# A graph layer on one core: the node layer's variance as a sum of squares on ScalarE instead of VectorE's statistics

## The chip, the cores and the metric

The kernel runs on one core of a Trainium2 chip. The metric is the device time of one execution in microseconds (us). Three runs of the kernel before took 723.09, 724.79 and 724.98 us; the median is 724.79 us.

The core has five instruction streams that run side by side and meet only at semaphores: PE (TensorE; its weight loads are listed apart, as PEld), DVE (VectorE), ACT (ScalarE), POOL (GpSimd) and SP (SyncE, which here issues nearly all DMAs). Each stream runs its instructions in the order in which they are written.

## The reference

One layer of a graph network over 128 graphs of 64 nodes with 128 features. Every ordered pair of nodes goes through a two-layer network; its results are summed with the adjacency as weights, and a second two-layer network works on each node.

```python
def _mlp(x, W1, b1, g, beta, W2, b2):
    h = x @ W1 + b1
    mu = jnp.mean(h, axis=-1, keepdims=True)
    var = jnp.var(h, axis=-1, keepdims=True)
    h = (h - mu) * jax.lax.rsqrt(var + LN_EPS) * g + beta
    h = jax.nn.gelu(h, approximate=False)
    return h @ W2 + b2

edge_out = _mlp(concat(slots_i, slots_j), We1, be1, ge, bge, We2, be2)
messages = jnp.einsum('bij,bijd->bid', adjacency * (1 - eye), edge_out)
delta = _mlp(concat(slots, messages), Wn1, bn1, gn, bgn, Wn2, bn2)
return slots + delta
```

The change concerns `var` of the second call, the node layer: 128 numbers per node, and 8192 nodes in all.

## The kernel before, in words

Four graphs are one *quad*, so there are 32 quads. A quad has 256 nodes, kept as two groups (a = 0, 1) of 128 nodes, one node per partition. Its 16384 pairs are worked on in 16 *units* u of 1024 columns. A unit goes down a chain of engines:

- PE multiplies a selector (`lsta`) by the rows of `gmov` into `up`, two matmuls a unit (L773). `up` has three buffers, so unit n waits until unit n - 3 has been read.
- DVE scales `up` into `z` (L646), one instruction a unit.
- ACT applies Gelu to `z`, giving `g` (L491).
- PE adds `g` up into `msg` with the adjacency weights, 64 matmuls for four units (L793). These four units make a *round*; the sums of one round are issued behind the matmuls of the next.

Into this stream of 16 units each engine weaves, at fixed unit numbers, the preparation of the next quads and the node layer of the quad before. Three pieces matter here.

*The node layer of quad k - 1*, during quad k. PE makes the hidden layer in `p` (L809, L810); DVE adds its bias behind u = 10, giving `hpre` (L619), and takes the variance behind u = 11: two BN_STATS (L624, L625) and, with the first guess of another square root (L571) between, two BN_AGGR (L628, L629), whose result is `mv`. `normalise` on POOL waits for `mv`, adds the epsilon (L402), raises to the power -1/2 (L404) and scales `hpre` to `n1` (L408). PE transposes `n1` at the next quad's start (L816), ACT applies Gelu (L485), PE makes the output (L822), DVE adds the residual (L636). The weights and biases are centred when the kernel starts, so that the mean of `hpre` over its features is zero; of `mv` only the variance is read.

*The edge products of quad k + 2*, also during quad k. PE computes them before unit 15 (L741, L743), ACT copies them to `ab` behind u = 11 (L459), and POOL splits them into a high and a low part (`split`, L328 and L330). On POOL `split(k + 2)` stands directly behind `normalise(k - 1)`. Behind it comes the next iteration's `newton` (L345 to L352).

*The loads.* SP waits for the split's second part and stores the products (L233); behind that, in SP's order, stand the loads of the *following* quad's second half: `gmov` for pair 1 (L244, L247) and `lsta` for pair 1 (L261, two DMAs). L244 also waits for the z of the last unit. Unit 8 of each quad, the first of the second half, waits on PE for these two loads (`g_in`, `l_in`).

Of the kernel before, what the change touches and what calls it, by code (L numbers as in the profile page):

```python
# [93 lines left out]
def build(nc, xw, w1_in, w2_in, const_in, select_in, out):  # L94
    ctx = ExitStack()
    with ctx:
# [70 lines left out]
        ms = sb("ms", [128, 2, GS])  # L167
        mT = sb("mT", [128, 2, 128])
        hpre = sb("hpre", [128, 2, D])
        stats = sb("stats", [128, 2, 6])  # L170
        mv = sb("mv", [128, 2, 2])
        vpe = sb("vpe", [128, 2])
        rstd = sb("rstd", [128, 2])
        n1 = sb("n1", [128, 2, D])
# [34 lines left out]

        ms_done = [sem(f"ms_done{n}") for n in range(2)]  # L210
        mT_full, mT_done = sem("mT_full"), sem("mT_done")
        h_full, h_read, stats_done, mv_done = sem("h_full"), sem("h_read"), sem("stats_done"), sem("mv_done")
        rstd_done, n1_done, n1T_full, g2_done = sem("rstd_done"), sem("n1_done"), sem("n1T_full"), sem("g2_done")
        y_full, out_done = sem("y_full"), sem("out_done")

# [100 lines left out]
        def _(pool):  # L316
# [81 lines left out]

            def normalise(k):

                pool.wait_ge(mv_done, k.count())
                nc.gpsimd.tensor_tensor(vpe[:], mv[:, :, 1], eps[:], ALU.add).then_inc(pool_rstd, 1)  # L402
                pool.wait_ge(pool_rstd, k.count())
                nc.gpsimd.tensor_tensor(rstd[:], vpe[:], minus_half[:], ALU.pow).then_inc(rstd_done, 1)  # L404
                pool.wait_ge(rstd_done, k.count())
                if (k - 1).exists():
                    pool.wait_ge(n1T_full, (k - 1).count())
                nc.gpsimd.tensor_tensor(n1[:], hpre[:], rstd[:].unsqueeze(2).to_broadcast([128, 2, D]),  # L408
                                        ALU.mult).then_inc(n1_done, 1)
# [36 lines left out]
        @block.scalar  # L446
        def _(act):
            def copy_abT(k):
                act.wait_ge(abT_full, k.count())
                if (k - 1).exists():  # L450
                    act.wait_ge(v_full, (k - 1).count())
                    act.wait_ge(sq_done, (k - 1).count())
                nc.scalar.activation(abT[:, 0], p[:, 0:256], ACT.Identity, bias=be1c_col[:])
                nc.scalar.copy(abT[:, 1], p[:, 256:512]).then_inc(abT_done, 1)

            def copy_ab(k, src):
                act.wait_ge(ab_full, k.count())
                act.wait_ge(lo_done, (k - 1).count())
                nc.scalar.copy(ab[:].rearrange("q a m f -> q (a m f)"), src).then_inc(ab_done, 1)  # L459

            def copy_rT(k):
                act.wait_ge(rT_full, k.count())
                if (k - 1).exists():
                    act.wait_ge(r_stored, (k - 1).count(16))
                src = (p[:, 256:384] if k.c else first_r).rearrange("q (pt tq p) -> q p tq pt", pt=8, tq=4)
                nc.scalar.copy(rT[:].rearrange("q p (tq pt) -> q p tq pt", tq=4), src).then_inc(rT_done, 1)

            def copy_messages(k, pair):
                act.wait_ge(sum_done, k.round_count(2 * pair + 1))
                if (k - 1).exists():  # L470
                    act.wait_ge(mT_full, (k - 1).count())
                    act.wait_ge(vb_done, (k - 1).count())
                nc.scalar.copy(ms[:, pair, 0:D + 1], msg[:, 0:D + 1]).then_inc(ms_done[pair], 1)  # L473

            def copy_mT(k):
                act.wait_ge(mT_full, k.count())
                if (k - 1).exists():
                    act.wait_ge(h_full, (k - 1).count())
                nc.scalar.copy(mT[:].rearrange("q a f -> q (a f)"), p[:, 0:256]).then_inc(mT_done, 1)  # L479

            def node_gelu(k):
                act.wait_ge(n1T_full, k.count())
                if (k - 1).exists():
                    act.wait_ge(y_full, (k - 1).count())
                nc.scalar.activation(g2T[:].rearrange("q a f -> q (a f)"), p[:, 0:256], ACT.Gelu,  # L485
                                     bias=w2[:, BGN_C:BGN_C + 1], scale=w2[:, GN_C:GN_C + 1]).then_inc(g2_done, 1)

            def edge_gelu(k, u):
                act.wait_ge(z_done, k.unit_count(u))
                slot = u % Z_RING  # L490
                nc.scalar.activation(g[:, slot, :, 0:D], z[:, slot], ACT.Gelu).then_inc(g_done, 1)  # L491

            def lsta_constants(n):
                nc.scalar.copy(lsta[n][:], select[:].unsqueeze(1).to_broadcast([128, 2, 16 * N])).then_inc(lsta_const, 1)

            def gmov_constants(n):
                nc.scalar.copy(gmov[n][K_S:128], gconst[K_S:128].rearrange("q t f -> q (t f)").unsqueeze(1)
                               .to_broadcast([32, 4, 4 * D])).then_inc(gmov_const, 1)

            act.wait_ge(zero_done, 1)  # L500
            nc.scalar.activation(warm[:, 0:1], zero[:], ACT.Gelu)
            nc.scalar.copy(wsel[1][:].rearrange("q t s -> q (t s)"),
                           zero[:].to_broadcast([128, UNITS * TILES * SLOT])).then_inc(wsel_zero, 1)
            act.wait_ge(centred, 1)
            copy_abT(Quad(0))
            act.wait_ge(ab_full, 1)
            nc.scalar.copy(ab_hl[:, :, :, 0], first_ab[0].rearrange("q (a m f) -> q a m f", a=2, m=2)).then_inc(hi_done, 1)
            act.wait_ge(select_loaded, 16)
            lsta_constants(0)
            copy_abT(Quad(1))  # L510
            copy_rT(Quad(0))
            act.wait_ge(rT_done, 1)
            nc.scalar.dma_start(store_r[0].rearrange("p q e -> q p e"), rT[:]).then_inc(r_stored, 16)
            act.wait_ge(s_done, 1)
            nc.scalar.dma_start(store_s[0].rearrange("a c q j -> q (a c) j"),
                                s_hl[:].bitcast(F32).rearrange("q a c j -> q (a c) j")).then_inc(s_stored, 16)
            copy_ab(Quad(1), first_ab[1])
            act.wait_ge(gconst_done, 1)
            gmov_constants(0)
            lsta_constants(1)  # L520
            gmov_constants(1)
            act.wait_ge(w2_loaded, 16)

            def iteration(k):
                for u in range(UNITS):
                    if u == 7:
                        if (k + 1).exists():
                            act.wait_ge(rT_full, (k + 1).count())
                        if (k - 1).exists():
                            copy_mT(k - 1)  # L530
                        if (k + 1).exists():
                            copy_rT(k + 1)
                    if u == 15 and (k - 1).exists():
                        node_gelu(k - 1)
                    if k.exists():
                        if u == 0 and k.c == 0:
                            act.wait_ge(ones_done, 1)
                        edge_gelu(k, u)
                    if u == 1 and (k + 2).exists():
                        copy_abT(k + 2)  # L540
                    if u == 3 and (k - 1).exists():
                        copy_messages(k - 1, 1)
                    if u == 10 and k.exists():
                        copy_messages(k, 0)
                    if u == 11 and (k + 2).exists():
                        copy_ab(k + 2, p[:])

            schedule(iteration)

        @block.vector  # L550
        def _(dve):
# [62 lines left out]
            def node_sum(k):  # L614
                dve.wait_ge(h_full, k.count())
                dve.wait_ge(vb_done, k.count())
                if (k - 1).exists():
                    dve.wait_ge(n1_done, (k - 1).count())
                nc.vector.tensor_tensor(hpre[:].rearrange("q a f -> q (a f)"), p[:, 0:256],  # L619
                                        vb[:].rearrange("q a f -> q (a f)"), ALU.add).then_inc(h_read, 1)  # L620

            def node_stats(k):
                dve.wait_ge(h_read, k.count())
                nc.vector.bn_stats(stats[:, 0], hpre[:, 0])  # L624
                nc.vector.bn_stats(stats[:, 1], hpre[:, 1]).then_inc(stats_done, 1)  # L625

            def node_mean(k):
                nc.vector.bn_aggr(mv[:, 0], stats[:, 0])  # L628
                nc.vector.bn_aggr(mv[:, 1], stats[:, 1]).then_inc(mv_done, 1)  # L629

            def finish(k):
                dve.wait_ge(y_full, k.count())
# [70 lines left out]
            def iteration(k):  # L703
                for u in range(UNITS):
# [8 lines left out]
                    if u == 10:  # L713
# [3 lines left out]
                            node_sum(k - 1)  # L717
                        if (k + 2).exists():
                            variance(k + 2)
                    if u == 11:  # L720
                        if (k - 1).exists():
                            node_stats(k - 1)
                        if (k + 2).exists():
                            first_guess(k + 2)
                        if (k - 1).exists():
                            dve.wait_ge(stats_done, (k - 1).count())
                            node_mean(k - 1)

            schedule(iteration)

# [258 lines left out]
```

## Time and profile before

| | |
|---|---|
| median of three runs | 724.79 us |
| the profiled execution | 723.63 us, of which the span is 721.5 us |
| PE busy | 683.1 us, 95% of the span |
| PEld busy | 551.2 us, 76% |
| DVE busy | 654.1 us, 91% |
| ACT busy | 603.7 us, 84% |
| POOL busy | 463.3 us, 64% |
| granted TensorE clock | 0.99 |

Busy time of an engine is the time in which it had an instruction under way; a DVE at 91% is thus idle 9% of the span, wherever that lies. The bracket at the end of a timeline row gives the idle time of the engine ahead of that instruction and what ended it; "issue" there means that the engine waited for nothing that the profile can name, which includes DMA landings that it does not tie to the instruction. The chain that ended last runs over PE for 86% of the span.

### The profile page before, as it was taken

What the parts mean: (1) busy time and instruction counts of PE and PEld (TensorE: products, weight loads), DVE (VectorE), ACT (ScalarE), POOL (GpSimd) and SP (SyncE); (2) the same over time, 40 slices, a digit from 0 to 9 for tenths busy, and PEclk for the clock granted to TensorE, in tenths of its full rate; (3) what the DMA queues carried; (4) which work ended last, traced back from release to release, by engine and by line L of the source; (5) the groups of instructions that cost most, each with busy time, mean ns of one, the idle gap of its engine ahead of it and who ended that gap; (6) DMA issues with size and microseconds to landing.
All of it is one profiled execution on the core that took longest, in us unless ns stands there. A gap on an engine that the chain in (4) does not pass through costs nothing.

```text
span 721.5 us, 25750 instructions
## 1 busy us (share of the span) xinstructions
PE 683.1 (95%) x10924; PEld 551.2 (76%) x10924; DVE 654.1 (91%) x817; ACT 603.7 (84%) x775; POOL 463.3 (64%) x825
## 2 busy tenths in 40 slices
PE   4699999999999999999999999999999999999995
PEld 3487777888888788878888778878887788878773
DVE  6499889999999999999999989999999999999993
ACT  5688798888889888889888879888888988888993
POOL 2736678666667766667866667866666776666612
PEclk9799999999999999999999999999999999999998
DMA  6866886776787776788677678777678867766720
GB/s 212 187 143 148 170 185 148 160 158 159 167 192 173 159 155 155 154 181 188 158 159 160 148 168 186 165 160 158 157 152 191 180 154 162 159 149 143 159 64 15
DMA packets 176306, 114.39 MB, mean 159 GB/s; under 512 B 54848, under 2 KB 165440, under 8 KB 176192
## 3 DMA queue, kind: packets, MB, share of 16 engines
q1 hardware_dynamic: 174624, 112.43, 70.1%
q8 instruction: 86, 1.41, 0.9%
q10 hardware_dynamic: 1568, 0.33, 0.2%
q14 instruction: 28, 0.23, 0.1%
HBM read 81.27 MB, written 31.46 MB: 156 GB/s over the span
## 4 chain that ended last, share of the span: by engine, by line
PE 86%; DVE 7%; DMA 3%; issue 2%; ACT 1%; SPq 0%; POOL 0%; POOLq 0%; DVEq 0%
PE up L773 35%; PE msg L793 31%; DVE z L646 5%; PE p L754 3%; PE p L736 2%; PE p L737 2%; PE p L822 2%; PE p L809 2%; PE p L810 2%; PE p L743 2%; PE p L741 2%; PE p L816 2%; PE p L802 1%; DMA xin<-in_xw 1%; DMA store_r<-rT 1%
## 5 line engine op out<-in xcount | busy, mean ns | idle before, releaser
L646 DVE TENSOR_TENSOR z<-up,rwa 128x1024 f32<-128x1024 f32 x512 | 595.7, 1216 | 42.5 <-PE up L773 39.1
L491 ACT ACTIVATE g<-z 128x1024 f32<-128x1024 f32 x512 | 527.5, 1060 | 40.7 <-DVE z L646 32.9
L773 PE MATMUL up<-gmov,lsta 114*128 114x512 f32 x1024 | 309.7, 424 | 13.7 <-issue 9.3
L793 PEld LDWEIGHTS msg<-g,wsel 128*32 128x32 f32 x8192 | 217.5, 110 | 46.3 <-issue 45.0
L793 PE MATMUL msg<-g,wsel 128*32 128x129 f32 x8192 | 252.3, 275 | 0.3 <-ACT g L491 0.3
L773 PEld LDWEIGHTS up<-gmov,lsta 114*128 114x128 f32 x1024 | 182.6, 196 | 62.4 <-issue 28.9
L402 POOL TENSOR_TENSOR vpe<-mv,eps 128x2 f32<-128x2 f32 x32 | 6.2, 195 | 143.9 <-DVE mv L629 143.9
L459 ACT COPY ab<-p 128x512 f32<-128x512 f32 x30 | 17.6, 586 | 36.8 <-PE p L743 36.8
L346 POOL TENSOR_TENSOR nt<-nt,ve 128x128 f32<-128x128 f32 x93 | 42.9, 461 | 7.3
L345 POOL TENSOR_TENSOR nt<-y 128x128 f32<-128x128 f32 x93 | 37.2, 400 | 8.5 <-DVE y L571 3.6
L347 POOL TENSOR_TENSOR nt<-newton_c,nt 128x128 f32<-128x128 f32 x93 | 37.3, 401 | 7.3
L330 POOL TENSOR_TENSOR ab_hl<-ab,ab_hl 128x512 fp32r<-128x512 f32 x31 | 40.1, 1292 | 2.5
L321 POOL TENSOR_TENSOR sq<-abT 128x512 f32<-128x512 f32 x31 | 32.3, 1042 | 13.8 <-DVE gconst L689 13.8
L328 POOL CAST ab_hl<-ab 128x512 fp32r<-128x512 f32 x31 | 19.0, 612 | 33.5 <-ACT ab L459 33.5
L378 POOL TENSOR_TENSOR wsel<-xin,const 128x512 f32<-128x512 f32 x32 | 35.7, 1116 | 0.0
L473 ACT COPY ms<-msg 128x129 f32<-128x129 f32 x64 | 17.1, 267 | 20.7 <-PE msg L793 20.7
L350 POOL TENSOR_TENSOR y<-y,nt 128x128 f32<-128x128 f32 x62 | 28.5, 460 | 4.9
L736 PE MATMUL p<-xin,w1c 128*128 128x256 f32 x64 | 22.7, 437 | 9.0 <-DVE w_ab L659 5.8
L387 POOL TENSOR_TENSOR vb<-v_r,ms 128x256 f32<-128x256 f32 x32 | 19.7, 616 | 14.1 <-ACT ms L473 14.1
L365 POOL TENSOR_TENSOR s_hl<-ve,r 128x128 fp32r<-128x128 f32 x62 | 27.4, 463 | 0.0
L369 POOL TENSOR_TENSOR s_hl<-std,s_hl 128x256 fp32r<-128x256 f32 x31 | 23.0, 743 | 4.5
L809 PE MATMUL p<-wc,mT 128*128 128x128 f32 x128 | 24.8, 274 | 0.6 <-ACT mT L479 0.6
(116 smaller groups left out, 684.1 us busy)
## 6 DMA issues: line engine op xcount, KB each, us to landing
gmov<-store_ab SPq DMA_DIRECT2D x64, 512.0 KB, 5.8
xin<-in_xw SPq DMA_DIRECT2D x32, 576.0 KB, 7.4
store_ab<-ab_hl SPq DMA_DIRECT2D x32, 512.0 KB, 3.5
gmov<-store_ab SPq DMA_DIRECT2D x64, 256.0 KB, 6.5
lsta<-store_s SPq DMA_DIRECT2D x128, 64.0 KB
store_s<-s_hl SPq DMA_DIRECT2D x31, 256.0 KB, 4.0
out_x<-outs SPq DMA_DIRECT2D x32, 128.0 KB, 3.9
rwa<-store_r SPq DMA_DIRECT2D x32, 64.0 KB, 1.8
```

Of the source, the lines that this page charges most:

```text
L321: nc.gpsimd.tensor_tensor(sq[:], abT[:], abT[:], ALU.mult).then_inc(sq_done, 1)
L330: nc.gpsimd.tensor_tensor(ab_hl[:, :, :, 1], ab[:], ab_hl[:, :, :, 0].bitcast(F32), ALU.subtract).then_inc(lo_done, 1)
L345: step(nc.gpsimd.tensor_tensor(nt[:, 0], y[:], y[:], ALU.mult))
L346: step(nc.gpsimd.tensor_tensor(nt[:, 1], nt[:, 0], ve[:], ALU.mult))
L347: step(nc.gpsimd.tensor_tensor(nt[:, 0], newton_c[:, n:n + 1].unsqueeze(2).to_broadcast([128, 2, N]), nt[:, 1], ALU.subtract))
L378: nc.gpsimd.tensor_tensor(wsel[k.ring(2)][:, :, 0:4].rearrange("q (a t) p -> q a t p", a=2), w.unsqueeze(3).to_broadcast([128, 2, 64, 4]), ...
L491: nc.scalar.activation(g[:, slot, :, 0:D], z[:, slot], ACT.Gelu).then_inc(g_done, 1)
L646: nc.vector.tensor_tensor(z[:, u % Z_RING], up[k.unit(u) % U_RING][:], rv.unsqueeze(2).to_broadcast([128, TILES, D]), ALU.mult).then_inc(z ...
L736: nc.tensor.matmul(p[:, 0:256], w1c[:, 0], xT, start=True, stop=True)
L773: last = nc.tensor.matmul(up[n % U_RING][:, 4 * par:4 * par + 4, :].rearrange("q t f -> q (t f)"), selector[:, h], gmov[pair][0:K_ROWS, 2 ...
L793: last = nc.tensor.matmul(msg[32 * c:32 * c + 32, 0:D + 1], ws[:, at0:at0 + 32], g[:, u % Z_RING, tile, 0:D + 1], start=(u % 8 == 0 and tl ...
L809: nc.tensor.matmul(o, mT[:, a], wc[:], start=True, stop=False)
```

## The change

The two BN_STATS and two BN_AGGR of DVE go. In their place ACT issues, behind the Gelu of u = 11 and ahead of the copy of `ab`, two activations with the function Square over `hpre`, one for each group of nodes. The scale is the root of 1/128, and each activation also writes the sum along its row, so that `var` holds the mean of the squares. `normalise` on POOL waits for `var_done` from ACT instead of `mv_done` from DVE.

```diff
+        hsq = sb("hsq", [128, 2, D])
+        var = sb("var", [128, 2])
...
             def normalise(k):
 
-                pool.wait_ge(mv_done, k.count())
-                nc.gpsimd.tensor_tensor(vpe[:], mv[:, :, 1], eps[:], ALU.add).then_inc(pool_rstd, 1)
+                pool.wait_ge(var_done, k.count())
+                nc.gpsimd.tensor_tensor(vpe[:], var[:], eps[:], ALU.add).then_inc(pool_rstd, 1)
...
+            def node_variance(k):
+
+                act.wait_ge(h_read, k.count())
+                if (k - 1).exists():
+                    act.wait_ge(pool_rstd, (k - 1).count())
+                for a in range(2):
+                    last = nc.scalar.activation(hsq[:, a], hpre[:, a], ACT.Square, scale=D ** -0.5,
+                                                accum_out=var[:, a:a + 1])
+                last.then_inc(var_done, 1)
...
+                    if u == 11 and (k - 1).exists():
+                        node_variance(k - 1)
                     if u == 11 and (k + 2).exists():
                         copy_ab(k + 2, p[:])
...
-            def node_stats(k):
-                dve.wait_ge(h_read, k.count())
-                nc.vector.bn_stats(stats[:, 0], hpre[:, 0])
-                nc.vector.bn_stats(stats[:, 1], hpre[:, 1]).then_inc(stats_done, 1)
-
-            def node_mean(k):
-                nc.vector.bn_aggr(mv[:, 0], stats[:, 0])
-                nc.vector.bn_aggr(mv[:, 1], stats[:, 1]).then_inc(mv_done, 1)
...
-                    if u == 11:
-                        if (k - 1).exists():
-                            node_stats(k - 1)
-                        if (k + 2).exists():
-                            first_guess(k + 2)
-                        if (k - 1).exists():
-                            dve.wait_ge(stats_done, (k - 1).count())
-                            node_mean(k - 1)
+                    if u == 11 and (k + 2).exists():
+                        first_guess(k + 2)
```

ACT, units 7 to 14 of one quad, before. `g<-z` is the Gelu of a unit, `ms<-msg` a copy of message sums, `ab<-p` the copy of the edge products.

```order
L491 ACTIVATE g<-z 128x8x128 [waits z_done] x4
L473 COPY ms<-msg 128x129 [waits vb_done,mT_full,sum_done]
L491 ACTIVATE g<-z 128x8x128 [waits z_done]
L459 COPY ab<-p 128x512 [waits lo_done,ab_full]
L491 ACTIVATE g<-z 128x8x128 [waits z_done] x3
```

The same place in the changed kernel, where the Gelu has line 501:

```order
L501 ACTIVATE g<-z 128x8x128 [waits z_done] x4
L473 COPY ms<-msg 128x129 [waits vb_done,mT_full,sum_done]
L501 ACTIVATE g<-z 128x8x128 [waits z_done]
L494 ACTIVATE hsq,var<-hpre 128x128 [waits pool_rstd,h_read]
L494 ACTIVATE hsq,var<-hpre 128x128
L459 COPY ab<-p 128x512 [waits lo_done,ab_full]
L501 ACTIVATE g<-z 128x8x128 [waits z_done] x3
```

The two Squares (`hsq,var<-hpre`) stand between the Gelu of unit 11 and the copy of `ab`; nothing else on ACT has moved.

DVE, units 10 to 15 of one quad, before. `hpre<-p,vb` is the node layer's sum, `y<-ve` the first guess.

```order
L619 TENSOR_TENSOR hpre<-p,vb 128x256 [waits vb_done,n1_done,h_full,v_full]
L565 TENSOR_SCALAR ve<-p 128x128 [waits s_done,v_full]
L646 TENSOR_TENSOR z<-up,rwa 128x1024 [waits u_full]
L624 BN_STATS stats<-hpre 128x6 [waits h_read]
L625 BN_STATS stats<-hpre 128x6
L571 TENSOR_SCALAR y<-ve 128x128 [waits ve_done]
L628 BN_AGGR mv<-stats 128x2 [waits stats_done]
L629 BN_AGGR mv<-stats 128x2
L646 TENSOR_TENSOR z<-up,rwa 128x1024 [waits u_full] x4
```

The same place in the changed kernel, where the scaling has line 649:

```order
L631 TENSOR_TENSOR hpre<-p,vb 128x256 [waits vb_done,n1_done,h_full,v_full]
L577 TENSOR_SCALAR ve<-p 128x128 [waits s_done,v_full]
L649 TENSOR_TENSOR z<-up,rwa 128x1024 [waits u_full]
L583 TENSOR_SCALAR y<-ve 128x128 [waits ve_done]
L649 TENSOR_TENSOR z<-up,rwa 128x1024 [waits u_full] x4
```

Four instructions have left DVE between units 11 and 12; the first guess alone stands there now. POOL's order is the same in both kernels; only the semaphore that L402 waits for is another.

## Rows read from the trace of the kernel before

**Rows 1.** Page, part 1: busy us (share of the span) xinstructions.

```profile
PE 683.1 (95%) x10924; PEld 551.2 (76%) x10924; DVE 654.1 (91%) x817; ACT 603.7 (84%) x775; POOL 463.3 (64%) x825
```

**Rows 2.** Timeline, unit 8 of quad 15 to quad 16's: start us, us, engine, instruction [idle before].

```profile
357.93 1.64 PE L773 MATMUL up<-gmov,lsta 114*128 114x512 f32 x6
...
363.74 0.28 DVE L624 BATCH_NORM_STATS2 stats<-hpre 128x6 f32<-128x128 f32 x1
...
363.81 1.67 PE L773 MATMUL up<-gmov,lsta 114*128 114x512 f32 x6
...
363.95 0.27 ACT L473 COPY ms<-msg 128x129 f32<-128x129 f32 x1 [0.69 <-PE msg L793]
364.11 1.06 ACT L491 ACTIVATE g<-z 128x1024 f32<-128x1024 f32 x1
...
364.35 0.15 DVE L629 BATCH_NORM_AGGREGATE mv<-stats 128x2 f32<-128x6 f32 x1
364.58 0.19 POOL L402 TENSOR_TENSOR vpe<-mv,eps 128x2 f32<-128x2 f32 x1 [4.21 <-DVE mv L629]
364.59 4.62 DVE L646 TENSOR_TENSOR z<-up,rwa 128x1024 f32<-128x1024 f32 x4
...
365.63 0.61 POOL L408 TENSOR_TENSOR n<-hpre,rstd 128x256 f32<-128x256 f32 x1
...
366.42 0.59 ACT L459 COPY ab<-p 128x512 f32<-128x512 f32 x1 [1.24 <-PE p L743]
...
366.90 2.96 ACT L491 ACTIVATE g<-z 128x1024 f32<-128x1024 f32 x3
367.07 0.61 POOL L328 CAST ab_hl<-ab 128x512 fp32r<-128x512 f32 x1 [0.83 <-ACT ab L459]
367.76 1.29 POOL L330 TENSOR_TENSOR ab_hl<-ab,ab_hl 128x512 fp32r<-128x512 f32 x1
...
368.69 0.44 PE L816 MATMUL p<-const,n 128*128 128x128 f32 x2
...
369.07 0.36 SPq L233 DMA_DIRECT2D store_ab<-ab_hl  x1
369.48 0.63 SPq L244 DMA_DIRECT2D gmov<-store_ab  x1
...
371.51 1.29 SPq L261 DMA_DIRECT2D lsta<-store_s  x2
...
378.99 0.77 PEld L773 LDWEIGHTS up<-gmov,lsta 114*128 114x128 f32 x4 [0.28 <-issue]
379.02 0.94 PE L773 MATMUL up<-gmov,lsta 114*128 114x512 f32 x3
...
379.77 1.22 DVE L646 TENSOR_TENSOR z<-up,rwa 128x1024 f32<-128x1024 f32 x1 [0.27 <-PE up L773]
```

**Rows 3.** Timeline of PEld: the weight load of unit 8 in quads 1, 28 and 29.

```profile
58.45 1.02 PEld L773 LDWEIGHTS up<-gmov,lsta 114*128 114x128 f32 x5 [0.72 <-issue]
...
636.00 1.00 PEld L773 LDWEIGHTS up<-gmov,lsta 114*128 114x128 f32 x5 [0.80 <-issue]
...
656.78 0.78 PEld L773 LDWEIGHTS up<-gmov,lsta 114*128 114x128 f32 x4
```

**Rows 4.** Busy time by stretch: engines (xinstructions), PE clock, DMA share, GB/s.

```profile
346.00:349.00 3.00, 3.00 (x67) 2.63 (x60) 2.58 (x3) 3.00 (x4) 2.76 (x5) 1.00 0.07 21
349.00:358.00 9.00, 8.94 (x152) 6.89 (x150) 8.67 (x9) 8.55 (x12) 8.00 (x17) 1.00 1.05 232
```

**Rows 5.** Groups on ACT: busy us, mean ns of one, idle before.

```profile
L473 ACT COPY ms<-msg 128x129 f32<-128x129 f32 x64 | 17.1, 267 | 20.7 <-PE msg L793 20.7
...
L501 ACT ACTIVATE warm<-zero 128x1 f32<-128x1 f32 x1 | 0.2, 203 | 0.0
```

**Rows 6.** Timeline of DVE in the last quad.

```profile
702.71 0.28 DVE L624 BATCH_NORM_STATS2 stats<-hpre 128x6 f32<-128x128 f32 x1
...
703.38 4.58 DVE L646 TENSOR_TENSOR z<-up,rwa 128x1024 f32<-128x1024 f32 x4
```

More of the change, by code:

```diff
@@ L169, in build @@
         hpre = sb("hpre", [128, 2, D])
-        stats = sb("stats", [128, 2, 6])
-        mv = sb("mv", [128, 2, 2])
+        hsq = sb("hsq", [128, 2, D])
+        var = sb("var", [128, 2])
         vpe = sb("vpe", [128, 2])
@@ L211, in build @@
         mT_full, mT_done = sem("mT_full"), sem("mT_done")
-        h_full, h_read, stats_done, mv_done = sem("h_full"), sem("h_read"), sem("stats_done"), sem("mv_done")
+        h_full, h_read, var_done = sem("h_full"), sem("h_read"), sem("var_done")
         rstd_done, n1_done, n1T_full, g2_done = sem("rstd_done"), sem("n1_done"), sem("n1T_full"), sem("g2_done")
```

## The prediction, made before the changed kernel had run

> **What bounds the kernel now.** I read the busy times first. PE is busy 95% of the span and DVE 91% [rows 1], so either could be what a quad waits for, and shares alone don't settle it. I therefore took the timeline of one period, from unit 8 of quad 15 to unit 8 of quad 16, and asked at each step what ended it [rows 2].
>
> On PE, unit 8 starts at 357.93 and unit 12 at 363.81, 5.88 us later. Right behind PE's sums (the message copy on ACT, 363.95, is released by them) comes the Gelu of unit 11, 364.11 to 365.17. On POOL the normalisation starts at 364.58, when DVE's variance is there, and ends at 365.63 + 0.61 = 366.24. Then POOL is idle for 0.83 us: the split waits for ACT's copy of `ab`, which itself waited 1.24 us for PE's edge products. The split starts at 367.07 and ends at 367.76 + 1.29 = 369.05. SP issues the store at 369.07, in the same moment, and behind it the loads at 369.48 and 371.51. Unit 8 of the next quad starts at 379.02. The period is 21.09 us.
>
> The end of that sum is the point. The weight load of unit 8 has 0.28 us of idle time ahead of it, put down to "issue". By the code it waits for nothing but the `z` of unit 5, which is long done, and the two loads for pair 1. The same idle time is 0.72 in quad 1 and 0.80 in quad 28, and there is some in each of the 28 quads between these two and with them; in quad 29, where the stream of loads runs out, there is none [rows 3]. So in 28 quads PE, however busy, meets a DMA landing at unit 8, and the loop unit 8, sums, products, copy, split, store, loads, unit 8 has no slack in it.
>
> Do these loads land later if they are issued later? The DMA engines are busy for 0.07 of the 3 us before the store's burst, and for 1.05 of the 9 us behind it, up to unit 8 at 357.93 [rows 4]. The burst starts from an idle queue and fills the engines until unit 8: what shifts its start shifts its end.
>
> **What the change removes.** From the first BN_STATS to the `z` of unit 12, DVE spends 364.59 - 363.74 = 0.85 us, and only the first guess stays there. But that `z` starts 364.59 - 363.81 = 0.78 us after PE began unit 12. Where DVE was idle and waited for PE, at unit 8, the same distance is 379.77 - 379.02 = 0.75 us [rows 2]. So unit 12 cannot be scaled more than 0.03 us earlier: the statistics lie in a time in which DVE would wait for PE. I count zero for it in quads 1 to 29. If PE were not in the way, it would be the second rival below. In quads 30 and 31 no more products are prepared and DVE works without waits; there 703.38 - 702.71 = 0.67 us falls away in each [rows 6]. I take 1.0 us of those 1.3, since ACT has the Squares to fit in there.
>
> **What it adds on ACT.** Two Squares behind the Gelu of unit 11 and ahead of the copy of `ab`. ACT waits 1.24 us at that place for PE, so the copy of `ab` stays where it is, and ACT itself loses nothing, as long as both Squares take less than about 1.24 + 0.11 us together. 0.11 is the overlap of neighbours on ACT: three Gelus take 2.96 us, not 3 x 1.06 [rows 2].
>
> **What it moves.** The variance. It was there at 364.58 for POOL. Now it comes after the Gelu of unit 11, which ends at 365.17. Write T for the time from the start of the first Square to the variance's being written. The first may start at 365.17 - 0.11 = 365.06. I take 0.08 us for POOL to see it; that is the distance from the end of DVE's last aggregation, 364.35 + 0.15, to L402, and 367.07 against the copy's end at 367.01 shows 0.06 for ACT [rows 2]. From L402 to the end of L408 it is 366.24 - 364.58 = 1.66 us. The split would then start at 365.06 + T + 0.08 + 1.66 = 366.80 + T, where it starts at 367.07 now. The 0.83 us in which POOL waited cover part; the delay is d = T - 0.27. Everything behind the split in POOL's and SP's order moves with it: newton, the store, both `gmov` loads, the `lsta` loads, and so unit 8. The transpose of `n1` on PE is at 368.69, and `n1` would be done at about 366.80 + T; that covers any T below 1.8.
>
> T is not in this trace, as no Square and no row sum is. The nearest rows are a copy of 128 x 129 at 267 ns and an activation of a single column at 203 ns [rows 5]. Low end: a Square is as long as that copy, writing the sum is free, and neighbours overlap by 0.11: T = 0.27 + 0.27 - 0.11 = 0.43. High end: writing the sum costs as much as a one-column activation, each time, with no overlap: T = 2 x (0.27 + 0.20) = 0.94. Nothing says that a sum along the row is written for nothing, and nothing that no overlap is left, so I take T = 0.70, the middle, and d = 0.43 us, with 0.16 and 0.67 as its ends.
>
> The Trainium skill, "ScalarE: Activation LUTs", section "What ACT_TABLE_LOAD costs", gives 186 ns + 0.833 ns a column for an activation with immediate scale and bias, and an overlap of 93 ns. For the Gelu that is 1039 ns, and the trace has 1060. A Square would take 293 ns by it, an estimate, T = 0.49 without the row sum, and the sum below would end 6 us lower.
>
> **The sum.** The normalisation of quad k - 1 delays unit 8 of quad k + 1. It exists from k = 1 on, and unit 8 meets the landing up to quad 28: that is quads 2 to 28, 27 times. 27 x 0.43 = 11.6 us more. Less 1.0 us in the last two quads. The profiled execution took 723.63 us, so this gives 734.2 us; its time is 1.16 us below the median of the three runs, on whose scale it is 735.4. I predict 735.4 us, 1.5% slower. With the ends of T: 27 x 0.16 = 4.3, less 1.3, gives 727.8; 27 x 0.67 = 18.1 less 1.0 gives 741.9.
>
> **Rivals.**
>
> *The Squares are dear.* If writing the sum costs so much that T passes 1.35, ACT's copy of `ab` comes late as well, and with it the Gelus. At T = 1.4, d is 1.13: 27 x 1.13 = 30.5, and the time 754. For it: no row here bounds such a write from above. Against: the whole activation of one column is 0.20. Chance 0.10.
>
> *DVE is the bound, and the kernel gets faster.* Then each quad gains about what the last one does, 0.67 us (there no first guess stands between), over 31 quads 20.8 us: 704. For it: DVE is at 8.67 of 9 us in the stretch ahead of unit 8 [rows 4], and its idle time in the period is short. It decides if PE could offer unit 12 earlier than 0.75 us ahead of 364.59; the rows put this at 0.03. The Trainium skill, "Perfetto Trace Analysis", section "Identifying the Most-Contended Engine", has one judge VectorE by occupancy, TensorE by its weight loads, and improve the engine that stands highest; by that, DVE's 91% stands above PEld's 76%, and the change is to the right engine. The trace speaks against it with those 0.03 us. Chance 0.06.
>
> *The delay is swallowed.* If the loads' end is set by other traffic and not by when they are issued, unit 8 stays, and only the end of the kernel gains: 724.8 - 1.0 = 723.8, no change. For it: the idle time ahead of unit 8 differs by quad (0.28 to 0.80) for issues at the same distance, so not everything in a landing is the issue. Against: the idle engines ahead of the burst. Chance 0.08, a quarter of it slower by enough to be seen.
>
> **How the numbers follow.** The loop that grows by T - 0.27 has the rest, 0.76; its own range is 727.8 to 742 us. 8 times in 10 I expect 727 to 745 us, which takes in part of the dear Squares and leaves the faster case out. A measurement of this kernel tells 0.3% (2.2 us) from no change: slower by more than that 0.76 + 0.10 + 0.02 = 0.88, within it 0.06, faster 0.06.
>
> **What would show it.** In the profile after: the split's wait for ACT's `ab` (0.83) is gone and POOL goes from L408 to the split without a gap; the wait at L402 ends on ACT; the period of a middle quad is 21.09 + T - 0.27, with T read off the Square rows; PE's idle time ahead of unit 8 is longer by as much; DVE's wait for PE at unit 12 takes the place of the statistics; ACT's copy of `ab` still ends a wait for PE. If the store is issued later but unit 8 isn't, the third step is wrong. If the period is shorter than 21.09, DVE was the bound. If T is outside 0.43 to 0.94, only the size was off.

## The result, and the profile after

The changed kernel takes 734.5 us (median of four runs, 731.4 to 736.5) against 724.7 us before (the median of four with one more run than the three above). The ratio is 1.0136, with a 95% interval from 1.0098 to 1.0175: slower by 1.4%. VectorE is busy for 17 us less (636.7 against 654.1) and the kernel takes 10 us more.

The profiled execution took 731.43 us and is the fastest of the four; its span is 729.2 us against 721.5. Page, part 1, of the changed kernel (busy us, share of the span, instructions):

```profile
PE 683.2 (94%) x10924; PEld 551.3 (76%) x10924; DVE 636.7 (87%) x689; ACT 621.7 (85%) x903; POOL 461.4 (63%) x825
```

PE has the same work as in [rows 1] in a longer span. ACT has 128 more instructions, four a quad where the program has two: the sums' reads are instructions of their own. The line of the Squares shows them (instruction, count: min/median/max ns, first and last start):

```profile
L494 ACT ACTIVATE hsq<-hpre x64: 292/298/309, 64.5 to 721.7; 128x128 f32<-128x128 f32 x64
L494 ACT ACTIVATION_READ_ACCUMULATOR hsq<-hpre x64: 186/189/193, 64.7 to 721.9; 128x1 f32 x64
```

The same stretch as in [rows 2], in the changed kernel: unit 8 of quad 15, and from its unit 12 to unit 8 of quad 16 (start us, us, engine, instruction, idle before). The scaling now has line 649, the unit's matmuls line 770, the Gelu line 501.

```profile
362.00 1.01 PEld L770 LDWEIGHTS up<-gmov,lsta 114*128 114x128 f32 x5 [0.67 <-DMA gmov<-store_ab]
362.04 1.18 PE L770 MATMUL up<-gmov,lsta 114*128 114x512 f32 x4 [0.47 <-issue]
...
367.92 1.67 PE L770 MATMUL up<-gmov,lsta 114*128 114x512 f32 x6
368.22 1.06 ACT L501 ACTIVATE g<-z 128x1024 f32<-128x1024 f32 x1
368.70 4.62 DVE L649 TENSOR_TENSOR z<-up,rwa 128x1024 f32<-128x1024 f32 x4 [0.63 <-PE up L770]
369.18 0.30 ACT L494 ACTIVATE hsq<-hpre 128x128 f32<-128x128 f32 x1
...
369.38 0.19 ACT L494 ACTIVATION_READ_ACCUMULATOR hsq<-hpre 128x1 f32 x1
...
369.47 0.30 ACT L494 ACTIVATE hsq<-hpre 128x128 f32<-128x128 f32 x1
...
369.67 0.19 ACT L494 ACTIVATION_READ_ACCUMULATOR hsq<-hpre 128x1 f32 x1
...
369.94 0.20 POOL L402 TENSOR_TENSOR vpe<-var,eps 128x2 f32<-128x2 f32 x1 [5.49 <-ACT hsq L494]
...
370.52 0.58 ACT L459 COPY ab<-p 128x512 f32<-128x512 f32 x1 [0.66 <-PE p L740]
...
370.99 0.61 POOL L408 TENSOR_TENSOR n<-hpre,rstd 128x256 f32<-128x256 f32 x1
...
371.55 0.61 POOL L328 CAST ab_hl<-ab 128x512 fp32r<-128x512 f32 x1
372.24 1.29 POOL L330 TENSOR_TENSOR ab_hl<-ab,ab_hl 128x512 fp32r<-128x512 f32 x1
...
373.55 0.36 SPq L233 DMA_DIRECT2D store_ab<-ab_hl  x1
...
373.96 0.63 SPq L244 DMA_DIRECT2D gmov<-store_ab  x1
...
383.43 1.24 PEld L770 LDWEIGHTS up<-gmov,lsta 114*128 114x128 f32 x6 [0.61 <-issue]
383.46 1.65 PE L770 MATMUL up<-gmov,lsta 114*128 114x512 f32 x6 [0.40 <-issue]
```

The reader is to see four things. DVE is idle for 0.63 us at the place where the statistics stood, and the `z` of unit 12 starts 0.78 us after PE began that unit, as before. The copy of `ab` still waits for PE. The split has lost its idle time (0.83 us in [rows 2]): it stands right behind L408, and `ab` has been there since 371.10. And from PE's unit 12 to the next quad's unit 8 it is 383.46 - 367.92 = 15.54 us, where it was 379.02 - 363.81 = 15.21.

Two rows bear on what PE waits for at unit 8. Ahead of quad 15's the profile names the load itself, `gmov<-store_ab`, as what ended the idle time. Ahead of quad 16's the idle time is 0.61 us, where [rows 2] has 0.28. From unit 8 to unit 8 it is 383.46 - 362.04 = 21.42 us, where it was 21.09.

The waits of the changed kernel (engine, line, waited for: us in total, times, longest):

```profile
POOL vpe L402 <- ACT hsq L494: 181.1, 32, 8.1
DVE z L649 <- PE up L770: 66.0, 116, 1.6
...
PEld up L770 <- issue: 34.5, 83, 1.6
...
POOL ab_hl L328 <- ACT ab L459: 9.1, 1, 9.1
```

The rows of the kernel before:

```profile
DVE z L646 <- PE up L773: 39.1, 87, 1.8
...
POOL ab_hl L328 <- ACT ab L459: 33.5, 30, 9.9
```

DVE waits for PE four times a quad and not three: 116 times in the whole, 29 for each, where it was 87. The new wait is the 0.63 us at unit 12; 29 of them are 18.3 us, and that is where the time taken from DVE went. The split's wait for ACT's `ab`, 30 times before, is left only once.

### The profile page after: what moved, and what is told of

It is laid out like the page before. It is cut to its first block, busy times and chain, and to the rows that moved or that the text cites. A ratio compares the mean times of both kernels' runs of the same rounds, so it can differ in the third digit from the quotient of the medians.

```text
span 729.2 us, 25781 instructions
## 1 busy us (share of the span) xinstructions
PE 683.2 (94%) x10924; PEld 551.3 (76%) x10924; DVE 636.7 (87%) x689; ACT 621.7 (85%) x903; POOL 461.4 (63%) x825
## 4 chain that ended last, share of the span: by engine, by line
PE 81%; DVE 6%; DMA 6%; issue 4%; ACT 1%; POOL 1%; SPq 1%; POOLq 0%; DVEq 0%
PE up L770 33%; PE msg L790 29%; DVE z L649 4%; PE p L751 3%; DMA gmov<-store_ab 2%; PE p L733 2%; PE p L806 2%; PE p L819 2%; PE p L807 2%; PE p L734 2%; PE p L740 2%; PE p L738 2%; PE p L813 1%; PE p L799 1%; DMA xin<-in_xw 1%
## 5 line engine op out<-in xcount | busy, mean ns | idle before, releaser
L770 PE MATMUL up<-gmov,lsta 114*128 114x512 f32 x1024 | 309.8, 424 | 22.7 <-issue 17.2
L770 PEld LDWEIGHTS up<-gmov,lsta 114*128 114x128 f32 x1024 | 182.8, 196 | 71.3 <-issue 34.5
L402 POOL TENSOR_TENSOR vpe<-var,eps 128x2 f32<-128x2 f32 x32 | 6.2, 195 | 181.1 <-ACT hsq L494 181.1
L390 POOL TENSOR_TENSOR vb<-vb,w 128x256 f32<-128x256 f32 x32 | 23.4, 732 | 2.5
```

What stands on the lines that cost most here:

```text
L770: last = nc.tensor.matmul(up[n % U_RING][:, 4 * par:4 * par + 4, :].rearrange("q t f -> q (t f)"), selector[:, h], gmov[pair][0:K_ROWS, 2 ...
```

## The experiments

The theory is the prediction's: the variance comes later, the split stands behind it on POOL, the store and the loads behind the split on SP, and unit 8 waits for the loads (the *loop*). Its rivals are that ScalarE's added work itself is what costs, and that the work taken from VectorE was worth something. Kernels of one group ran on one chip beside runs of the kernel before; the two groups had different chips, where the kernel before took 724.0 and 720.4 us, so ratios are compared. The first four experiments are the first group. A line `...` in a cut of code stands for lines left out.

**The Squares one unit earlier.** Same instructions, other place:

```diff
+                    if u == 10 and (k - 1).exists():
+                        node_variance(k - 1)
                     if u == 10 and k.exists():
                         copy_messages(k, 0)
-                    if u == 11 and (k - 1).exists():
-                        node_variance(k - 1)
```

> The two Squares of the changed kernel stand one unit earlier on ScalarE: behind the Gelu of unit 10 and ahead of the copy of the message sums, where ScalarE waits 0.69 us for TensorE anyway. Loop theory (the late variance delays the split and with it the loads of unit 8): the variance is there about 0.7 us sooner than in the kernel before, the split waits for the copy of the edge products again, all of the loss comes back: 723 to 725 us. Rival, ScalarE's load (0.68 us more work a quad on an engine that is 85% busy): the same work is still there, so the time stays at 732 to 736 us.

Measured: 722.5 us, half a microsecond under the expected range; ratio 0.9981 (0.9952 to 1.0009). All of the loss is back, with the same work on ScalarE. Its timeline, same quad:

```profile
364.59 0.19 ACT L494 ACTIVATION_READ_ACCUMULATOR hsq<-hpre 128x1 f32 x1
...
364.86 0.20 POOL L402 TENSOR_TENSOR vpe<-var,eps 128x2 f32<-128x2 f32 x1 [3.61 <-ACT hsq L494]
364.88 0.27 ACT L473 COPY ms<-msg 128x129 f32<-128x129 f32 x1
...
365.52 4.62 DVE L649 TENSOR_TENSOR z<-up,rwa 128x1024 f32<-128x1024 f32 x4 [0.63 <-PE up L770]
...
368.00 0.62 POOL L328 CAST ab_hl<-ab 128x512 fp32r<-128x512 f32 x1 [1.47 <-ACT ab L459]
```

The Squares fill the time in which ACT waited for the message sums ([rows 2] has 0.69 us there). The split has idle time again, 1.47 us, and ends a wait for `ab`. DVE's idle 0.63 us at unit 12 is as in the changed kernel, so it isn't what made that one slow, and it makes this one no faster.

**Both: statistics kept on VectorE, Squares added, GpSimd waits for both.**

The edit is of the kernel before:

```diff
                 pool.wait_ge(mv_done, k.count())
+                pool.wait_ge(var_done, k.count())
...
+                    if u == 11 and (k - 1).exists():
+                        node_variance(k - 1)
```

> VectorE keeps its statistics and ScalarE takes the Squares as well; GpSimd waits for both. Nothing is taken from VectorE. Loop theory: as slow as the changed kernel but for what the removal saved in the last two quads, about 1 us: 734 to 737 us. Rival, the removal of the statistics paid back part of the loss: then this kernel is slower than the changed one by what it paid, up to 0.63 us in each of 29 quads, 18 us: up to 752 us.

Measured: 737.4 us, ratio 1.0194 (1.0141 to 1.0248), by the ratios 4 us over the changed kernel. This is just above the 734 to 737 us that the loop theory expected, and far from 752. Part of the difference is another thing than the statistics:

```profile
372.04 0.19 ACT L497 ACTIVATION_READ_ACCUMULATOR hsq<-hpre 128x1 f32 x1
372.38 0.20 POOL L405 TENSOR_TENSOR vpe<-mv,eps 128x2 f32<-128x2 f32 x1 [5.53 <-ACT hsq L497]
```

POOL starts 0.15 us after the last read's end, where it took 0.08 us in the changed kernel; this kernel waits there for two semaphores. 27 times 0.07 are 1.9 us. What the removal gave back is then about 2 us, which is less than the intervals of the two ratios can tell from nothing.

**Squares that nobody waits for.** The kernel before, with the Squares added behind the Gelu of unit 11; GpSimd goes on with VectorE's variance. (VectorE also waits for the Squares before it writes the next `hpre`, a quad later.)

```diff
...
+                    if u == 11 and (k - 1).exists():
+                        node_variance(k - 1)
                     if u == 11 and (k + 2).exists():
                         copy_ab(k + 2, p[:])
```

> The kernel before, with the two Squares added on ScalarE behind the Gelu of unit 11, but nothing on GpSimd waits for them: the variance is still VectorE's. Loop theory: the Squares lie in the 1.24 us in which ScalarE waits for TensorE, so the time is that of the kernel before, 724 to 726 us. Rival, ScalarE's load: 732 to 737 us, as it does the same work as in the changed kernel.

Measured: 724.2 us, ratio 0.9997 (0.9968 to 1.0027). The Squares themselves cost nothing:

```profile
365.69 0.19 ACT L496 ACTIVATION_READ_ACCUMULATOR hsq<-hpre 128x1 f32 x1
...
366.54 0.59 ACT L461 COPY ab<-p 128x512 f32<-128x512 f32 x1 [0.66 <-PE p L758]
...
367.19 0.61 POOL L330 CAST ab_hl<-ab 128x512 fp32r<-128x512 f32 x1 [0.83 <-ACT ab L461]
```

ACT is idle for 0.66 us behind them as in the changed kernel, and the split has its 0.83 us as in the kernel before. ScalarE's load is out as the cause.

**No variance at all.** The changed kernel without the Squares, so with neither these nor the statistics. GpSimd waits for the node layer's sum and takes the epsilon once more in the variance's place, so the result lacks the variance.

```diff
-                pool.wait_ge(var_done, k.count())
-                nc.gpsimd.tensor_tensor(vpe[:], var[:], eps[:], ALU.add).then_inc(pool_rstd, 1)
+                pool.wait_ge(h_read, k.count())
+                nc.gpsimd.tensor_tensor(vpe[:], eps[:], eps[:], ALU.add).then_inc(pool_rstd, 1)
...
-                    if u == 11 and (k - 1).exists():
-                        node_variance(k - 1)
```

> Neither the statistics nor the Squares: GpSimd waits for the node layer's sum only and takes twice the epsilon for the variance, so the variance is left out of what is computed. This is the whole of what the removal from VectorE can be worth. Loop theory: nothing in quads 1 to 29, where VectorE then waits for TensorE, and about 1 us at the end: 723 to 725 us. Rival, VectorE is the bound: 0.63 to 0.77 us a quad, 704 to 708 us.

Measured: 721.4 us, under the 723 to 725 expected; ratio 0.9977 (0.9946 to 1.0007). The four statistics instructions of all quads take 28 us together. Leaving them out and putting nothing in their place is worth about 2 us here (1.7 by the ratio, 2.7 by the medians), if anything. VectorE's busy time falls by 6.9 us alone, from 654.1 to 647.2, as the first guess takes longer in this kernel (the last section).

```profile
362.54 0.61 POOL L408 TENSOR_TENSOR n<-hpre,rstd 128x256 f32<-128x256 f32 x1
362.65 0.58 DVE L581 TENSOR_SCALAR y<-ve 128x128 int32<-128x128 int32 x1
...
363.48 4.62 DVE L647 TENSOR_TENSOR z<-up,rwa 128x1024 f32<-128x1024 f32 x4 [0.25 <-PE up L768]
```

The `z` of unit 12 waits for PE here too, so the longer first guess hides no gain.

**A third Square** in the changed kernel, its result unused, ahead of the two:

```diff
...
+                nc.scalar.activation(hsq3[:], hpre[:, 0], ACT.Square, scale=D ** -0.5, accum_out=var3[:])
                 for a in range(2):
                     last = nc.scalar.activation(hsq[:, a], hpre[:, a], ACT.Square, scale=D ** -0.5,
```

> The changed kernel with a third Square, whose result nobody reads, ahead of the two. In the profile of the changed kernel a Square and the read of its sum follow one another at 0.29 us. Loop theory: the variance comes 0.29 us later still, the split with it, 27 times: 7.8 us more than the changed kernel, 741 to 744 us. Rival, ScalarE's load alone: the copy of the edge products still waits for TensorE (0.66 us in the changed kernel), so ScalarE's stream does not move and the time stays at 733 to 736 us.

Measured: 736.9 us; the kernel before took 720.4 us on this chip, so the ratio is 1.0247 (1.0202 to 1.0292). Against the changed kernel's 1.0136 that is 1.1% or 8.0 us more, where 7.8 were expected; the two intervals together leave some 4 us on either side. As absolute times the expected 741 to 744 us were missed, since this chip is 4 us faster on the kernel before.

```profile
375.16 0.59 ACT L461 COPY ab<-p 128x512 f32<-128x512 f32 x1 [0.36 <-PE p L743]
...
376.50 0.61 POOL L330 CAST ab_hl<-ab 128x512 fp32r<-128x512 f32 x1
```

ACT's copy still waits for PE, so ScalarE's stream did not move; only the split did. The table under *The loop* below has by how much.

**The loads ahead of the store.** In SP's order the store of the next products moves behind the loads of the second half:

```diff
                     load_g(k, 1)
                     load_s(k, 1)
+                if k.c >= 1 and (k + 1).exists():
+                    store_products(k + 1)
...
-                if (k + 2).exists():
-                    store_products(k + 2)
```

This was done to the changed kernel, to the kernel before, and to the one with the early Squares.

> The changed kernel, with SyncE issuing the loads of the second half (gmov and lsta for pair 1) ahead of the store of the next products instead of behind it. The loads then wait for the last unit's z alone and no longer for the split. Loop theory: the late variance delays nothing that unit 8 waits for; the landing comes some 2 us sooner, TensorE's waits at unit 8 (26 us in all in the changed kernel, 17 in the one before) go: 706 to 713 us, faster than both kernels. Rival, the loss lies elsewhere (ScalarE, GpSimd): the waits come back at another place, not below 722 us.

> The kernel before with the same exchange in SyncE's order: the loads of the second half ahead of the store. Loop theory: TensorE's waits at unit 8 go, 707 to 714 us, and within 2 us of the changed kernel with this exchange, as the variance's time no longer matters. Rival, the variance's lateness costs something at another place too: the changed kernel with the exchange stays 5 to 10 us behind this one.

> Both remedies: the Squares behind the Gelu of unit 10 and the loads ahead of the store. Loop theory: with the loads out of the loop the place of the Squares is of no more account: within 1.5 us of the changed kernel with the exchange, 706 to 713 us. Rival, as there: a difference of several us between the two would show another path from the variance.

Measured, with 720.4 us for the kernel before:

| loads ahead of the store in | us | ratio (interval) |
|---|---|---|
| the changed kernel | 706.6 | 0.9823 (0.9794 to 0.9852) |
| the kernel before | 706.8 | 0.9822 (0.9798 to 0.9845) |
| the kernel with early Squares | 705.4 | 0.9803 (0.9779 to 0.9828) |

All three are faster than both kernels by about 2% or more, and they are within 1.5 us of each other: with the loads out of the loop it doesn't matter where or when the variance is made. The last two lie just under their expected ranges (707 and 706 us at the low end). The changed kernel with this exchange, quads 15 and 16:

```profile
353.49 1.67 PE L770 MATMUL up<-gmov,lsta 114*128 114x512 f32 x6
354.26 4.62 DVE L649 TENSOR_TENSOR z<-up,rwa 128x1024 f32<-128x1024 f32 x4 [0.66 <-PE up L770]
...
357.81 1.29 POOL L330 TENSOR_TENSOR ab_hl<-ab,ab_hl 128x512 fp32r<-128x512 f32 x1
...
358.91 0.63 SPq L244 DMA_DIRECT2D gmov<-store_ab  x1
...
361.63 0.44 SPq L233 DMA_DIRECT2D store_ab<-ab_hl  x1
...
368.37 0.78 PEld L770 LDWEIGHTS up<-gmov,lsta 114*128 114x128 f32 x4
368.40 0.95 PE L770 MATMUL up<-gmov,lsta 114*128 114x512 f32 x3
```

The first load is issued at 358.91, 0.03 us after the last `z` (358.88) and before the split has ended (359.10). The weight load of unit 8 has no idle time ahead of it any more, and from unit 12 to unit 8 it is 14.91 us: 0.30 less than before the change, 0.63 less than after it. PE's idle time ahead of all matmuls of L770 is 3.1 us (page, part 5), where the changed kernel has 22.7, and PE is at 96%.

## Why the prediction was right, and where its sizes were off

*The loop.* From the weight load of unit 8 in quad 1 to that in quad 28 the kernel before took 636.00 - 58.45 = 577.55 us [rows 3]. The same two rows of the changed kernel, and that of quad 29:

```profile
57.35 1.24 PEld L770 LDWEIGHTS up<-gmov,lsta 114*128 114x128 f32 x6 [0.48 <-issue]
...
644.58 1.01 PEld L770 LDWEIGHTS up<-gmov,lsta 114*128 114x128 f32 x5 [0.92 <-issue]
...
665.37 1.24 PEld L770 LDWEIGHTS up<-gmov,lsta 114*128 114x128 f32 x6
```

587.23 us: 9.68 more in 27 quads, 0.36 each. Quad 29 has no idle time, as before. The prediction had 0.43 each and 11.6 in all, so this term was 2 us too large.

In single quads PE's idle time at unit 8 goes either way (0.48 us in quad 1, where it was 0.72). Over all units it is 9.0 us more (page, part 5, before and after: busy us, mean ns | idle before):

```profile
L773 PE MATMUL up<-gmov,lsta 114*128 114x512 f32 x1024 | 309.7, 424 | 13.7 <-issue 9.3
...
L770 PE MATMUL up<-gmov,lsta 114*128 114x512 f32 x1024 | 309.8, 424 | 22.7 <-issue 17.2
```

The same two distances in the other traces, one execution each, show that the loop grows with the split's delay, and within 1.2 us with nothing else that was changed. The first is from the end of unit 11's Gelu to the split's start, the median of the quads 2 to 27; the second is the time of the 27 quads.

| kernel | Gelu to split, us | 27 quads, us |
|---|---|---|
| before | 1.89 | 577.55 |
| Squares one unit earlier | 1.89 | 577.40 |
| Squares that nobody waits for | 1.89 | 578.72 |
| no variance | 1.89 | 577.79 |
| the changed kernel | 2.27 | 587.23 |
| both | 2.33 | 590.55 |
| a third Square | 2.56 | 593.71 |

The third Square delays the split by 0.29 us over the changed kernel, as expected; 6.5 us of the 27 x 0.29 = 7.8 arrive in the loop.

*T.* (From the first Square's start to the written variance.) 0.70 was the middle of two ends, 0.43 and 0.94, and no row spoke for the middle; 369.67 + 0.19 - 369.18 = 0.68 us is what the trace has. That it lies so close is luck. The two parts were each near the row they were taken from: a Square takes 0.30 (0.27 for the copy), the read of its sum 0.19 (0.20 for the activation of one column). The sum's cost is that of the high end and the overlap that of the low one: the read starts 0.10 us before its Square ends, and the next Square 0.10 before the read ends.

*The rule for the length of an activation.* The Trainium skill, "ScalarE: Activation LUTs", section "What ACT_TABLE_LOAD costs", makes 293 ns of a Square, an estimate; the trace agrees, with 298. T worked out from it was 0.49, without the read of the sum, and so 0.19 short.

*The delay.* From the Gelu of unit 11's end to the split it was 367.07 - 365.17 = 1.90 us, and is 371.55 - 369.28 = 2.27: d = 0.37, where T - 0.27 gives 0.41 for the measured T. The 0.04 is a step that the sum did not have: with nothing to wait for, the split starts 0.05 us before L408's end (371.60).

*The landing.* The loads land as long after their issue as before: 383.46 - 373.96 = 9.50 us from L244 to unit 8, against 9.54. Moving the burst moved its end, as the idle DMA engines ahead of it had said, and the rival that swallows the delay is out.

*VectorE.* At most 0.03 us a quad was to come from the statistics; 0.78 us from PE's unit 12 to its `z`, unchanged, says 0.00. That the highest occupancy names the engine to relieve, as "Perfetto Trace Analysis" of the Trainium skill has it in "Identifying the Most-Contended Engine", did not hold for the statistics of this kernel: without any variance the gain is at most 0.5%, by the lower end of the interval.

*The end.* From unit 8 of quad 28 to the end of the span it was 721.5 - 636.0 = 85.5 us and is 729.2 - 644.6 = 84.6: 0.9 us less, with 1.0 predicted.

*The sum.* 9.7 less 0.9 is 8.8 us on the predicted terms, where 10.6 had been forecast; the medians differ by 9.8. The profiled execution shows only 7.8 us, because it reached unit 8 of quad 1 1.1 us sooner, which nothing in the change explains; in the traces of the first five experiments, whose instructions up to there are the same, that unit starts between 58.2 and 60.1 us. So the closeness of the time, 734.5 against 735.4, is partly luck, in T and in the spread of the runs; what the experiments bear out is the mechanism and 0.36 us a quad.

## What to carry to other kernels

An engine's high busy share said little here about what its work was worth: look at what ends the wait of the next instruction behind that work, and whether the same time would be spent waiting for someone else. When a step is moved to another engine, find what stands behind its consumer in that consumer's own order: here a few numbers per node held up GpSimd, behind it the split, behind that a store, and behind the store loads that had nothing to do with either. Such a queue behind a waiting DMA was worth more than the step itself: putting the loads ahead of the store gained 14 us where all of the statistics were worth about 2, if anything.

## What the runs showed that I had not expected

In the kernel without a variance, the first guess on DVE (128 x 128, no PSUM operand) takes 580 ns in the median, where the same instruction takes 207 in the kernel before and 218 in the changed one. There it runs at 362.65, while POOL multiplies `n` (362.54 to 363.15). The 29 first guesses of that kernel that run beside this multiplication take 574 to 587 ns; the first three, which don't, take 217 to 229. In the other kernels the two don't overlap. So the long time goes with POOL's multiplication; what in it holds DVE up, no run separates. It cost nothing in time there, as DVE still waited 0.25 us for PE behind it.

```profile
L581 DVE TENSOR_SCALAR y<-ve x32: 217/580/587, 11.4 to 662.7; 128x128 int32<-128x128 int32 x32
```

That row is the first guess in the kernel without a variance, with its count and its shortest, median and longest duration in ns.

With waits for two semaphores ahead of it, POOL's L405 started 0.14 us after the later event in 30 of 32 quads of the experiment with both (0.15 in its rounded rows); with one, L402 started 0.08 us after it.
